# Two result blocks at a time in front of VectorE's part of a gelu group, in a mixture-of-experts stage

**Profiler page.** One profiled execution on the slowest core, in us unless ns is written; L12 is line 12 of the kernel. 1 busy time (PEld: TensorE's weight loads), 2 busy tenths in 40 slices (PEclk: granted clock), 3 DMA queues, 4 the chain that ended last, 5 costly groups with the idle time before them and its releaser, 6 DMA issues.

```text
span 5397.6 us, 16809 instructions
## 1 busy us (share of the span) xinstructions
PE 5349.5 (99%) x5468; PEld 3157.8 (59%) x5468; DVE 673.9 (12%) x1882; ACT 766.1 (14%) x1125; POOL 381.4 (7%) x347
## 2 busy tenths in 40 slices
PE   9999999999999999999999999999999999999997
PEld 3133334344253442434488788877777777778886
DVE  1001100111101111011111111111111111111112
ACT  1211111111111111111111111111111111111112
POOL 1000000000000000001001111000000000001001
DMA  2101010010100111010000011111100000011112
GB/s 83 47 15 47 13 50 20 3 47 20 50 17 6 47 59 37 21 44 24 25 21 24 17 29 33 28 28 28 28 25 25 25 25 25 23 25 41 41 39 66
DMA packets 57694, 171.10 MB, mean 32 GB/s; under 512 B 10384, under 2 KB 26896, under 8 KB 51728
## 3 DMA queue, kind: packets, MB, share of 16 engines
q1 hardware_dynamic: 38698, 137.99, 7.7%
q0 software_dynamic: 18768, 31.76, 3.1%
q10 hardware_dynamic: 150, 0.41, 0.0%
HBM read 98.55 MB, written 71.57 MB: 32 GB/s over the span
## 4 chain that ended last, share of the span: by engine, by line
PE 99%; POOL 0%; DMA 0%; ACT 0%; DVE 0%; issue 0%; SPq 0%; ACTq 0%; POOLq 0%
PE PH L1765 23%; PE PO L984 13%; PE PS L1001 13%; PE PB L1064 9%; PE PY L1796 7%; PE PY L1801 6%; PE PB L1796 4%; PE PY L1797 4%; PE PA L1051 3%; PE PA L1032 3%; PE PB L1797 2%; PE PT L1776 2%; PE PB L1098 2%; PE PB L1125 2%; PE PA L1041 1%; PE PA L1150 1%
## 5 line engine op out<-in xcount | busy, mean ns | idle before, releaser
L1765 PE MATMUL PH<-XP,W1P 128*128 128x512 f32 (+1 forms) x1104 | 1254.6, 1497 | 0.0
L1765 PEld LDWEIGHTS PH<-XP,W1P 128*128 128x128 f32 x1104 | 919.8, 920 | 310.5 <-issue 310.5
L984 PE MATMUL PO<-E,VA 128*32 128x512 f32 x1024 | 723.2, 2778 | 0.0
L1001 PE MATMUL PS<-OPB,OPA 102*128 102x512 bf16 x512 | 686.0, 1628 | 0.0
L1001 PEld LDWEIGHTS PS<-OPB,OPA 102*128 102x128 bf16 x512 | 101.8, 221 | 879.8 <-issue 879.8
L1796 PE MATMUL PY<-W2P,HP 128*128 128x512 f32 x288 | 501.7, 1742 | 0.0
L608 ACT ACTIVATE E<-PS,VV 128x1024 f32<-128x1024 f32 x256 | 285.5, 1115 | 1116.4 <-PE PS L1001 1116.4
L1064 PE MATMUL PB<-WB,OTN 128*128 128x256 f32 x256 | 344.2, 1707 | 0.0
L1801 PE MATMUL PY<-W2P,HP 128*128 128x256 f32 x480 | 331.9, 1049 | 0.0
L1796 PEld LDWEIGHTS PY<-W2P,HP 128*128 128x128 f32 x288 | 263.2, 914 | 106.8 <-issue 106.8
L1801 PEld LDWEIGHTS PY<-W2P,HP 128*128 128x128 f32 x480 | 323.0, 939 | 3.5 <-issue 3.5
(11 more groups left out here) (245 smaller groups left out, 3557.7 us busy)
## 6 DMA issues: line engine op xcount, KB each, us to landing
expert_rows<-ZERO SPq DMA_DIRECT2D x8, 4160.0 KB, 12.0
WG<-experts SPq DMA_DIRECT2D x23, 1152.0 KB, 5.1
WG<-experts SPq DMA_DIRECT2D x23, 1028.0 KB
OPB<-q_parts SPq DMA_DIRECT2D x192, 64.0 KB
q_parts<-QP SPq DMA_DIRECT2D x48, 128.0 KB
OPA<-q_parts SPq DMA_DIRECT2D x31, 192.0 KB
choice_rows<-ZERO SPq DMA_DIRECT2D x1, 5120.0 KB, 14.2
X<-x SPq DMA_DIRECT2D x8, 512.0 KB, 7.5
```

What stands on the lines that cost most here:

```text
L984: i = t.matmul(PO[32 * h:32 * h + 32, :], VA[:, par, 2 * jp + jc, 4 * g + h, :], E[:, s % 2, h, jc, :], start=(jp == 0 and jc == 0), stop= ...
L1001: ins = t.matmul(PS[:, u % 2, jc, :], OPA[0:KA, m, key:key + P], OPB[0:KA, m, hh * N:hh * N + N], start=True, stop=True)
L1765: last = m.matmul(PH[:, u % BANKS, at:at + w], W1P[:, a, k * HID + c * P:k * HID + c * P + P], XP[:, o, k, 0:w], start=(k == 0 and (a, o) ...
```

**Starting point.**

- timed, median of 3: 1068.73 us (1066.77, 1068.73, 4425.39)
- profiled execution, its own span: 5397.6 us
- PE busy: 5349.5 us (99%)
- ScalarE busy: 766.1 us
- VectorE busy: 673.9 us
- VectorE `HP` subtraction (L1706): 156 of 128x512, mean 692 ns
- ScalarE gelu (L1607): 128x512 and 128x256, mean 597 ns

**Task.**

```python
def _L0_ffn_ref(x, w_router, w1, b1, w2, b2):
    xf = x.reshape(-1, 256)
    topk_w, topk_idx = jax.lax.top_k(jax.nn.softmax(xf @ w_router, axis=-1), 2)
    weights = jnp.sum(topk_w[..., None] * jax.nn.one_hot(topk_idx, 8), axis=1)
    h = jax.nn.gelu(jnp.einsum('te,ieh->tih', xf, w1) + b1)
    out = jnp.einsum('tih,ihe->tie', h, w2) + b2
    return jnp.sum(out * weights[..., None], axis=1)
...
x = x + _layernorm(_L0_attn_ref(_layernorm(x), ...))
x = x + _layernorm(_L0_ffn_ref(_layernorm(x), ...))
```

**Modification.** In `hidden`, VectorE ends the unit before's blocks ahead of its wait for ScalarE's copy, blocks 0 and 1 ahead of group 0, blocks 2 and 3 (pairs only) ahead of group 1. Before, one block followed each of the first groups.

```diff
         def hidden(t, j):
             u = first_group(t) + j
+            if t >= 1 and j < blocks_of(t - 1) // 2:
+                for i in (2 * j, 2 * j + 1):
+                    result(t - 1, i)
             dve.wait_ge(h_hi, u + 1)
             v.tensor_tensor(region(1, j), PH[:, u % BANKS, :], region(0, j).bitcast(f32), ALU.subtract
                             ).then_inc(h_lo, 1)
-            if t >= 1 and j < blocks_of(t - 1):
-                result(t - 1, j)
```

**Effect.** The kernel now needs 1.3% more time.

The changed kernel takes 1080.92 us (median of four runs, 1078.47 to 1082.64) against 1067.84 us, a ratio of 1.0132 (95% interval 1.0108 to 1.0157): about 14 us slower (0.0132 x 1067.84). The forecast was 1071 us, between 1062 and 1080: the measured time lies 0.92 us above that range.

What follows compares the result with a forecast made beforehand. TensorE was taken as the bound, stalling at unit heads when VectorE frees PH banks late. +3 us over ten joined pairs, 1.4 us back in seven single units, nothing in five others: +2 us, so 1071 us, 8 in 10 between 1062 and 1080.

Steps and rivals of the forecast that it cites:

- What bounds the head of a pair: Head of each expert unit: with three PH banks, TensorE may start group g+3 only when VectorE has ended group g.
- VectorE's sequence in a pair: Joined pair after the change: two blocks end at 3.32 us, subtraction 0 at about 3.95, subtraction 1 at about 6.55.
- TensorE's pace: Group at a unit's head: about 1.54 us, bank wanted at 6.16; stall 0.4 against 0.1 us, +3 us over ten pairs.
- The single units: Seven single units: sums come free before TensorE's second half wants them, giving back about 0.2 us each, 1.4 us.
- Units 1 to 5: The five units that aren't joined: one instruction a block, so they gain or lose nothing.
- The slower rival: Ten joined pairs: TensorE's group far shorter, both double blocks (1.98 us each) stall it fully; about 1107 us, chance 0.06.
- The faster rival: Unit heads: VectorE, idle until the first gelu, paces units; filling that gap gives some 10 us, about 1059 us, chance 0.03.

Runs made afterwards that it cites:

- second trace of the kernel before: The kernel before, unchanged, run once more for a trace in which TensorE runs at the pace of the timed runs; 1070.7 us.

**Why the prediction had the mechanism of the pairs and missed the size.**

The main cause, 8.1 of the 14 us, is VectorE's double block in front of gelu group 1 (the second) of each joined pair. It makes VectorE free the second PSUM bank of `PH` too late, and TensorE, which has three banks, stands still 0.76 to 0.79 us in each of ten pairs. With the new order in the ten pairs alone the kernel took 8.1 us more (5.3 to 10.8); with the new order everywhere but blocks 2 and 3 put behind groups 1 and 2, one each, the pairs ran without a gap and the kernel was 4.2 us slower than before (1.8 to 6.5) in place of 14.1.

**What bounds the head of a pair: right.** The forecast took the three banks of `PH` as the limit, and VectorE's subtraction as what frees them. In the trace of the changed kernel TensorE waits 21.4 us for that subtraction, in the second trace of the kernel before 6.3 us.

**VectorE's sequence in a pair: right.** The forecast had two blocks end 3.32 us into the unit, subtraction 0 at 3.95 and subtraction 1 at 6.55 us. Measured from the unit's first matmul (752.12): two blocks 3.36 (755.00 + 0.48), subtraction 0 3.97 (755.41 + 0.68), subtraction 1 6.40 us (757.83 and about 0.69).

**TensorE's pace: the term that was mis-sized.** The forecast took a group of six matmuls as 1.54 us, from the 7.78 us of the trace shown ahead of it, divided by the ratio of the whole times, 5.05. A group takes 1.41 us: in that trace the groups were 5.5 times as long (7.78 / 1.41) where the whole was 5.05 times as long. The forecast itself had said "perhaps less", and did not carry that into its sum. TensorE therefore wants the second bank back at 5.64 us, not at 6.16, and a delay of some 0.9 us stands where 0.4 was forecast. It had also left 0.1 us of stall to the old order; in fact that order stalls no pair. So the pairs cost not 3 us but 8.1 us by the timed runs. In the traces, from the first matmul of the last unit ahead of the ten pairs to the first of the single units pass 935.92 - 680.35 = 255.57 us before and 945.65 - 680.21 = 265.44 us after, 9.9 us more:

```profile
680.35 9.96 PE L1765 MATMUL PH<-XP,W1P 128*128 128x512 f32 x42
...
935.92 5.77 PE L1765 MATMUL PH<-XP,W1P 128*128 128x256 f32 x48
```

```profile
680.21 10.04 PE L1766 MATMUL PH<-XP,W1P 128*128 128x512 f32 x42
...
945.65 5.78 PE L1766 MATMUL PH<-XP,W1P 128*128 128x256 f32 x48
```

(The times at the left are the starts; the first row of each shows 42 of its 48 matmuls.)

**The single units: wrong sign.** The forecast gave back 1.4 us, since the sums come free before the second product wants them. They do, and a wait of about 0.3 us per unit goes. But it put the double block in front of group 0 of a single unit at nothing. There VectorE is late already: in the trace of the changed kernel notes and the last two weight pieces hold it until 991.16, 2.65 us after the unit's first matmul (988.51); the forecast had worked out 1.34 us for a pair, and nothing for a single unit. With two blocks on top, the subtraction of group 0 comes late for TensorE's fourth group by 0.67 us. That group's gelu stands ahead of the next unit's weight pieces and turned rows on ScalarE and VectorE, and TensorE now waits about 0.5 us for those rows at the start of the next unit, where the second trace of the kernel before shows no such wait in the late single units. The delay goes round from unit to unit, while the wait that was removed was not on that round. That last step is read from the traces; no run took it away by itself. With the new order in the single units alone the kernel took 2.7 us more (0.5 to 4.8).

**Units 1 to 5: wrong.** The forecast said they gain or lose nothing, as a block is one instruction there, and took every duration on VectorE as unchanged. With the new order in them alone the kernel took 2.8 us more (0.9 to 4.8). In the four traces in which VectorE ends two blocks in front of group 0 of these units, its instruction that writes `DUMP` takes 2.51 to 2.52 us, in the three traces without that 0.22 us. There it starts 0.82 to 0.83 us ahead of GpSimd's weighing of the bias (1.9 us), with the new order only 0.51 to 0.53 us ahead, and then it ends 0.08 to 0.09 us behind GpSimd's. Three subtractions stand behind it, and TensorE waits 1.64 to 1.70 us for the first. Both instructions read two tensors in SBUF. By the Trainium skill, "SBUF — State Buffer", section "Who interferes with whom", a VectorE instruction with two SBUF inputs contends with a GpSimd instruction that reads SBUF, and one of them blocks until the other has ended; the common end agrees. The section also says that issue order decides who blocks; by the starts shown VectorE was first, and by its usual 0.22 us would have been done before GpSimd began, and yet it was the one held. So on this point the measurement goes against the rule, unless GpSimd's start is shown too late, as its spans are rough; the rows don't settle which. Nor does the collision make all of the 2.8 us. The unit that holds it lasts 27.87 us (651.82 to 679.69) with the new order in units 1 to 5 alone, against 25.22 us (655.13 to 680.35) in the second trace of the kernel before, 2.65 us more. Of this 0.85 us are lost ahead of the collision, where TensorE waits 1.99 us in place of 1.12 us for the subtraction of group 0 and begins the unit's fourth group after 6.44 us in place of 5.59; some 1.8 us are left for the collision, and no run took it away by itself.

**The slower rival.** It was named with the right mechanism (a shorter TensorE group, so that the double blocks stall it) but priced at the extreme, 1107 us, as if both double blocks stood on TensorE's path in full; only the second one stalls a pair, and by 0.9 us. The measured time lies between. **The faster rival**, that VectorE paces the units and the idle time ahead of the first gelu is worth filling, is not borne out: VectorE waits for ScalarE's copies in the later groups of a pair (1.72 us ahead of the subtraction of group 4, 0.71 us ahead of those that follow), so it has time to spare later in the unit and not in front of group 1.

The three parts, each by its own run, make 8.1 + 2.7 + 2.8 = 13.6 us; all together took 14.1 us. The forecast's terms for them were 3, -1.4 and 0 us, 1.6 in all. Of the 12 us that it fell short, 5.1 come from the pairs, 4.1 from the single units and 2.8 from units 1 to 5.

**What to carry to other kernels.**

Work that no one waits for yet belongs behind the instruction that frees a buffer, in portions that fit into the lead that the buffers give: here one block per group (1.52 us against TensorE's 1.41) was hidden by three banks with some 0.1 us to spare, and two blocks in front of one subtraction were not. Ask when the waiting engine wants each buffer back, and take the pace of that engine from a trace at the speed that is timed, for a stall is the difference of two near-equal times: 0.13 us of error in a group became 0.5 us over four groups and 5 us over ten units. An order that moves an instruction in time also changes what it runs beside on other engines.

**What the runs showed of the hardware that was not expected.**

- The same 128x58 instruction of VectorE took 0.22 us where it started 0.82 us ahead of GpSimd's 1.9 us multiply, and 2.51 us where it started 0.51 us ahead of it.
- A wait of TensorE costs more than its idle time in the profile: 0.78 us is shown ahead of group 4, but from the first matmul to the turn of the next tokens pass 764.32 - 752.12 = 12.20 us against 761.33 - 750.07 = 11.26 us without the wait, 0.94 us more. The matmuls overlap, and the last one of the row before the gap is shown until its end. The Trainium skill, "Perfetto Trace Analysis", warns in its opening note that matmul busy time is a bad metric for how close a kernel is to its roofline, because matmuls are pipelined. These rows agree that matmuls overlap: the 48 of the row before last 11.41 us, and the next row starts 11.26 us after them. So starts are what to subtract here.
